# A graph network block with routed experts: another order of tiles and pieces, and expert results scattered to the rows of their tokens

### What is the reference?

```python
xn = layernorm(x)                                   # x: 3125 x 256, edges: 50000, sorted by dst
def gin(h, W1, b1, W2, b2, eps, gamma, beta):       # three layers
    agg = segment_sum(h[src], dst)
    z = (1 + eps) * h + agg
    return relu(layer_norm(relu(z @ W1 + b1) @ W2 + b2 + h, gamma, beta))
def mix(xn):                                        # linear attention and an MLP of 768
    q, k, v = split(xn @ w_qkv + b_qkv)
    xf = q @ softmax((k * scale).T @ v)             # 4 heads of 64
    y = xn + xf
    return y + gelu(layernorm(y) @ w_fc1 + b_fc1) @ w_fc2 + b_fc2
x = x + gin3(xn) + mix(xn)
tokens = layernorm(x)
probs = softmax(tokens @ router_w.T)                # 8 experts, the best 2, weights normed
moe = tokens
for e in range(8):
    moe += combine[:, e] * (gelu(tokens @ w1[e] + b1[e]) @ w2[e] + b2[e])
return x + moe
```

### Which lines change?

1. x and dst are loaded as 120 and 5 rows, where one DMA took 125; dst comes earlier.
2. The low halves of the first features (`low`) move from the loop of the first norms to that of the mix branch. The counts of edges below each tile are all made within the attention's chain, and the windows start at tile 2 (`T_WIN`).
3. Layers 1 and 2 take 48 turns each, some with two pieces; the tiles' own work comes in runs of four turns.
4. The areas of sorted rows are filled with zeros from SBUF and with numbers of spare rows. Each token row carries its row number in a 257th column (N is added for its second place).
5. Each unit reads that column as an index, and GpSimd scatters its results to `y_dram`, row of the token, or of the token plus N. There are 12 result buffers (6 before). Each tile then comes back with two plain loads (120 and 5 rows).
6. The residual and the normalized token are joined by ScalarE (`x * (1 + rs) - mean * rs`), where GpSimd added two tiles. SyncE's order of loads and stores changes with it.

```diff
-    XS = 6
+    XS, YS = 6, 12
-        DENSE = 8 * NC
-        AT = [0, NT + 4, NT + 4 + DENSE]
-        FIRST = [[t + 9 for t in range(NT)]] + [[AT[l] + (12 + t if t < 4 else 8 + 2 * t) for t in range(NT)] for l in (1, 2)]
-        UNIT_AT = AT[2] + DENSE + 1
+        DENSE = 8 * NC - 8
+        AT = [0, NT + 6, NT + 6 + DENSE]
+        FIRST = [[t + 9 for t in range(NT)]] + [[AT[l] + (8 + t if t < 8 else min(4 + 8 * (t // 4) + t % 4, DENSE))
+                                                 for t in range(NT)] for l in (1, 2)]
+        UNIT_AT = AT[2] + DENSE + 2
-        PIECES = [(c, f, a) for h in range(2) for c in range(2) for f in range(KD) for a in (2 * h, 2 * h + 1)]
-        PIECES += [(c, f, a) for c in range(2, NC) for f in range(KD) for a in range(4)]
+        PIECES = [[(c, f, 0), (c, f, 1)] for c in range(2) for f in range(KD)]
+        PIECES += [[(c, f, a)] for c in range(2) for f in range(KD) for a in (2, 3)]
+        PIECES += [[(c, f, a)] for c in range(2, NC - 1) for f in range(KD) for a in range(4)]
+        PIECES += [[(NC - 1, f, a), (NC - 1, f, a + 1)] for f in range(KD) for a in (0, 2)]
-        T_WIN = 8
+        T_WIN = 2
+        WIDE = 120
             def load_x(first, count, nth):
-                sp.dma_start(x_all[:, first:first + count, :],
-                             x[first * P:(first + count) * P, :].rearrange("(t p) d -> p t d", p=P)).then_inc(x_ld[nth], 16)
+                rows = x[first * P:(first + count) * P, :].rearrange("(t p) d -> p t d", p=P)
+                for r in (slice(0, WIDE), slice(WIDE, P)):
+                    sp.dma_start(x_all[r, first:first + count, :], rows[r, :, :]).then_inc(x_ld[nth], 16)
...
-            for area in xs_drams:
-                for r in range(0, area.shape[0], N):
-                    w = min(N, area.shape[0] - r)
-                    sp.dma_start(area[r:r + w, :], x[0:w, :]).then_inc(u_fill, 16)
+            sp.wait_ge(u_zero, 2)
+            for area, first, n in zip(xs_drams, unit_base, UNITS):
+                rows = area.rearrange("(q p) d -> p q d", p=128)
+                sp.dma_start(rows[:, :, 0:D], zeros.rearrange("p (a d) -> p a d", a=1).broadcast_to([128, n, D])).then_inc(u_fill, 16)
+                sp.dma_start(rows[:, :, D:D + 1], spare[:, first:first + n].rearrange("p (q a) -> p q a", a=1)).then_inc(u_fill, 16)
...
-            def store_unit(q):
-                sp.wait_ge(u_y, q + 1)
-                sp.dma_start(unit_rows(ys_drams, q), ys[:, q % XS, :]).then_inc(u_st[q % XS], 16)
...
+            def load_results(t):
+                g = group_of[t]
+                if t == GROUPS[g][0]:
+                    for i in range(YS):
+                        last = unit_base[g] + UNITS[g] - 1
+                        sp.wait_ge(u_st[i], 16 * ((last - i) // YS + 1))
+                if t >= 4:
+                    sp.wait_ge(y_acc, t - 3)
+                for r in (slice(0, WIDE), slice(WIDE, P)):
+                    sp.dma_start(yg[r, t % 4, :, :], y_rows[t * P + r.start:t * P + r.stop, :, :]).then_inc(y_ld[t % 4], 16)
+
+            def store_out(t):
                 sp.wait_ge(y_acc, t + 1)
-                sp.dma_start(out[tile_cols(t), :], hrow[:, t, 0:D]).then_inc(x_out, 16)
+                sp.dma_start(out[tile_cols(t), :], x_all[:, t, :]).then_inc(x_out, 16)
+
+            beside = {}
+            for t in range(GROUPS[0][1]):
+                beside.setdefault(unit_base[1] + 8 + t * (UNITS[1] - 8) // GROUPS[0][1], []).append(t)
+            for q in range(NUNIT):
+                load_unit(q)
+                for t in beside.get(q, []):
+                    load_results(t)
+            for t in range(GROUPS[1][0], NT):
+                load_results(t)
+                store_out(t - GROUPS[1][0])
+            for t in range(GROUPS[1][1], NT):
+                store_out(t)
# VectorE
-            for i in range(NT + 4):
-                for fn, lag in ((stats, 0), (norm, 2), (aggr, 0), (low, 4)):
+            for i in range(NT + 2):
+                for fn, lag in ((stats, 0), (norm, 2), (aggr, 0)):
-            count_below(8)
+            count_below(16)
...
-            count_below(2)
+            count_below(8)
...
-            count_below(4)
...
-                for fn, lag in ((mix_out, 9), (mix_norm, 3), (mix_pre, 1), (starts, 1), (below, 0), (convert, 5), (tables, 7)):
+                for fn, lag in ((mix_out, 9), (mix_norm, 3), (mix_pre, 1), (starts, 1), (below, 0), (low, 2), (convert, 5), (tables, 7)):
...
                 slot[q] = dve.value_load(units[0:1, g, q - unit_base[g]:q - unit_base[g] + 1], min_val=0, max_val=X - 1)
+                dve.wait_ge(u_ld[q % XS], 16 * (q // XS + 1))
+                if q >= YS:
+                    dve.wait_ge(u_st[q % YS], 16 * (q // YS))
+                elif q == 0:
+                    dve.wait_ge(a_add, 2 * NC * KD)
+                v.tensor_copy(to[:, q % YS:q % YS + 1], xs[:, q % XS, D:D + 1]).then_inc(u_to, 1)
...
# ScalarE
+            def tok_acc(t):
+                act.wait_ge(t_c, group_of[t] + 1)
+                a.activation(x_all[:, t, :], x_all[:, t, :], ACT.Identity, bias=c0[:, t:t + 1], scale=c1[:, t:t + 1]).then_inc(t_acc, 1)
# GpSimd
-            def tok_acc(t):
-                pool.wait_ge(t_t, t + 1)
-                g.tensor_tensor(hrow[:, t, 0:D], hrow[:, t, 0:D], tok[:, t, :], ALU.add).then_inc(t_acc, 1)
-
-            def gather(t):
...
+            def unit_out(q):
+                pool.wait_ge(u_y, q + 1)
+                g.indirect_dma_start(out=y_dram, out_offset=bass.IndirectOffsetOnAxis(ap=to[:, q % YS:q % YS + 1], axis=0),
+                                     in_=ys[:, q % YS, :], in_offset=None).then_inc(u_st[q % YS], 16)
+
+            def second_place(n):
+                first, tiles = GROUPS[n]
+                pool.wait_ge(u_sc[n], 16 * tiles)
+                ids = tok[:, first:first + tiles, D:D + 1]
+                mark(g.tensor_scalar(ids, ids, float(N), None, ALU.add))
...
-                some_scatters(3 if turn < SHORT else 1, turn)
+                some_scatters(2, turn)
...
             second_weight(1)
-            for t in range(GROUPS[1][0], NT):
-                for k in range(2):
-                    scatter(t, k)
-            for t in range(NT):
-                tok_acc(t)
-            for t in range(NT):
-                gather(t)
+            second = [(t, k) for k in range(2) for t in range(GROUPS[1][0], NT)]
+            for n, (t, k) in enumerate(second):
+                if n == GROUPS[1][1]:
+                    for q in range(2):
+                        unit_out(out_units)
+                        out_units += 1
+                    second_place(1)
+                scatter(t, k)
+                if n % 2:
+                    unit_out(out_units)
+                    out_units += 1
+            for q in range(out_units, NUNIT):
+                unit_out(q)
```

More of the change, by code:

```diff
@@ L106, in graph_block_kernel @@
         tokens = sb("tokens", [128, NT * D])
-        work = sb("work", [128, 4348])
-        small = sb("small", [128, 330])
+        work = sb("work", [128, 4104])
+        small = sb("small", [128, 325])
         def carve(area, at=0, end=None):
@@ L138, in graph_block_kernel @@
         st2 = take(P, 2, 6)
-        mv2 = take(P, 2, 2)
+        mv2 = take(P, NT, 2)
         ve2 = take(P, 2)
-        rs2 = take(P, 2)
+        rs2 = take(P, NT)
         nb = take(P, 2)
@@ L183, in graph_block_kernel @@
         iota_q = take(1, QM)
-        unit_e = take(1, QM)
-        units = take(1, len(GROUPS), QM, dt=i32)
         TM = max(TOKEN_GROUPS)
@@ L195, in graph_block_kernel @@
         assert 4 * TM * X <= 4 * P and free + X * X + 4 * X <= 4 * P
+        take = carve(zT[:, 0, 4 * P:8 * P])
+        lead = take(P, NT)
+        expd = take(P, NT)
+        wrec = take(P, NT)
+        wts = take(P, 2, NT)
+        posf = take(P, 2, NT)
+        pos = take(P, 2, NT, dt=i32)
+        unit_e = take(1, QM)
+        units = take(1, len(GROUPS), QM, dt=i32)
+        c0 = take(P, NT)
+        c1 = take(P, NT)
         take = carve(arena)
@@ L272, in graph_block_kernel @@
         OHR = take(128, KW, NI, dt=fp16)
+        zeros = arena[:, TABLE:TABLE + D]
+        spare = arena[:, TABLE + D:TABLE + D + NUNIT]
         WALL = TABLE + HS - X * UW
@@ L278, in graph_block_kernel @@
         take = carve(arena, 0, WALL)
-        xs = take(128, XS, D)
+        xs = take(128, XS, D + 1)
         xT = take(128, 2, KD, 128)
@@ L282, in graph_block_kernel @@
         wcur = take(128, 3, UW)
-        ys = take(128, XS, D)
+        ys = take(128, YS, D)
+        to = take(128, YS, dt=i32)
         yg = take(P, 4, 2, D)
@@ L360, in units_due, with pieces_due @@
             return list(range(first, first + UNITS_A_TURN)) if turn < TURNS - 1 else list(range(first, NUNIT + 4))
-        PIECES = [(c, f, a) for h in range(2) for c in range(2) for f in range(KD) for a in (2 * h, 2 * h + 1)]
```

(113 more changed lines are left out.)

41 lines of the change are left out of this document (17 added, 24 removed).

### What does the profiler show before the change?

How to read it: one execution, slowest core, us unless ns; L and a number is a source line. 1 busy time by engine, 2 the same in 40 slices (tenths; PEclk the granted TensorE clock), 3 DMA queues, 4 the chain that set the end, 5 groups by cost and what they waited for, 6 DMA issues and landing times.

```text
span 1257.2 us, 20782 instructions
## 1 busy us (share of the span) xinstructions
PE 1041.6 (83%) x7252; PEld 792.2 (63%) x7252; DVE 660.3 (53%) x1553; ACT 360.0 (29%) x1077; POOL 482.6 (38%) x724
## 2 busy tenths in 40 slices
PE   3879999968988888897899998999997656999840
PEld 2738999946777777784465555555554455888730
DVE  2766222389988888622474333235555334556633
ACT  1403333224444545522021122112110112444410
POOL 2428554000133433334242223223224752685735
PEclk9858999967999999999899999999998876899985
DMA  4410110071000000020000000400000213555634
GB/s 126 136 58 2 13 44 21 22 243 46 2 1 2 1 2 1 1 89 22 22 1 1 1 1 1 121 10 1 2 1 16 60 52 108 160 155 154 182 110 130
DMA packets 71601, 66.60 MB, mean 53 GB/s; under 512 B 26498, under 2 KB 67806, under 8 KB 71319
## 3 DMA queue, kind: packets, MB, share of 16 engines
q1 hardware_dynamic: 58695, 52.30, 13.7%
q0 software_dynamic: 12800, 12.92, 4.1%
HBM read 40.70 MB, written 32.78 MB: 58 GB/s over the span
## 4 chain that ended last, share of the span: by engine, by line
PE 65%; DVE 15%; POOL 8%; issue 5%; DMA 3%; ACT 2%; SPq 1%; POOLq 0%; DVEq 0%
PE bank L783 14%; PE bank L759 10%; PE bank L699 5%; PE bank L814 5%; PE bank L707 5%; PE bank L888 5%; PE bank L899 4%; PE bank L800 3%; PE bank L742 3%; POOL small L1824 2%; POOL xs_rows L1941 2%; DVE tokens L1254 2%; DVE work L1290 2%; DVE small L1294 2%; PE bank L681 2%
## 5 line engine op out<-in xcount | busy, mean ns | idle before, releaser
L1823 POOL TENSOR_SCALAR small<-small 125x1 f32<-125x1 f32 x150 | 43.6, 291 | 507.2 <-DVE small L1295 393.9
L759 PE MATMUL bank<-arena,HsA 125*128 125x250 fp8e4 (+1 forms) x1300 | 161.8, 266 | 0.0
L783 PE MATMUL bank<-arena 125*128 125x500 fp8e4 (+1 forms) x700 | 148.0, 364 | 0.0
L783 PE MATMUL bank<-arena,HsA 125*128 125x500 fp8e4 (+1 forms) x700 | 147.3, 365 | 0.0
L1691 ACT ACTIVATE arena<-bank 125x500 fp8e4<-125x500 f32 (+1 forms) x175 | 94.9, 546 | 121.0 <-PE bank L742 120.8
L759 PEld LDWEIGHTS bank<-arena,HsA 125*128 125x128 f16 x1300 | 116.3, 97 | 11.0
L783 PEld LDWEIGHTS bank<-arena,HsA 125*128 125x128 f16 x700 | 67.5, 104 | 67.6 <-issue 6.6
L783 PEld LDWEIGHTS bank<-arena 125*128 125x128 f16 x700 | 66.6, 100 | 67.7 <-issue 7.5
L1290 DVE TENSOR_TENSOR work<-bank,rows_area 125x256 f32<-125x256 f32 x75 | 31.9, 425 | 144.9 <-PE bank L814 143.6
L1254 DVE TENSOR_TENSOR tokens<-tokens 128x1024 f16<-128x1024 f16 x150 | 104.3, 721 | 3.3 <-PE bank L742 3.1
L1713 ACT ACTIVATE rows_area<-work 125x256 f32<-125x256 f32 x75 | 31.3, 417 | 253.6 <-DVE work L1302 230.3
(11 more groups left out here) (250 smaller groups left out, 1807.6 us busy)
## 6 DMA issues: line engine op xcount, KB each, us to landing
arena<-xs_rows SPq DMA_DIRECT2D x64, 128.0 KB, 3.1
ys_rows<-arena SPq DMA_DIRECT2D x64, 128.0 KB, 3.1
xs_rows<-in_x SPq DMA_DIRECT2D x2, 3125.0 KB, 21.1
arena<-in_L_ffn_w SPq DMA_DIRECT2D x16, 256.0 KB, 3.4
h_rows<-rows_area SPq DMA_DIRECT2D x5, 625.0 KB
acc_rows<-tokens SPq DMA_DIRECT2D x5, 625.0 KB
tokens<-acc_rows SPq DMA_DIRECT2D x5, 625.0 KB
out_x<-rows_area SPq DMA_DIRECT2D x25, 125.0 KB
```

What stands on the lines that cost most here:

```text
L759: ins = mm(bank[4 + f][:, 0:w * P], lhsT=HsA[:, i, part, f * 128:(f + 1) * 128], rhs=table[:, at:at + w, i, :], start=(i == 0 and part == ...
L783: ins = mm(bank[b][:, 0:w * P], lhsT=hs_of(l)[:, i, part, f * 128:(f + 1) * 128], rhs=table[:, 4 * c:4 * c + w, i, :], start=(i == 0 and p ...
```

### How fast was the old version?

| | |
|---|---|
| three runs | 1259.33, 1261.14, 1263.57 us |
| the profiled execution | 1259.05 us, span 1257.2 us, mean granted clock 0.913 |
| TensorE, VectorE, ScalarE, GpSimd busy | 1041.6, 660.3, 360.0, 482.6 us |
| layer 2's last tiles, 1000 to 1060 us | TensorE busy 36.22 us, clock 0.67 |
| the units, about 1056 to 1210 us | TensorE busy, 64 units |
| behind the last unit, 1220 to 1258 us | TensorE 0.00, VectorE 10.73, GpSimd 23.05 us |

### What was predicted before the run?

The prediction saw the front waiting for x, TensorE's turns limiting layers 1 and 2, and GpSimd's transfers and output stores limiting units and end. Its terms, -20 -3 -10 +12 -6 = -27, gave 1234 us, range 1212 to 1254 us.

### Did it help?

The kernel now needs 4.1% less time.

| | before | after |
|---|---|---|
| median of four runs | 1261.74 us | 1211.12 us |
| ratio, 95% interval | | 0.9592, 0.9554 to 0.9631 |
| span of the profiled execution, mean granted clock | 1257.2 us, 0.913 | 1208.0 us, 0.917 |
| TensorE busy | 1041.6 us | 1039.1 us |

The change takes 50.6 us away; 27 were forecast, and 1211.12 lies under the range. TensorE does the same work: its busy time falls by 2.5 us, the span by 49.2 us, so nearly all of the gain is time in which TensorE had stood idle.

What follows compares the result with a forecast made beforehand.

Steps and rivals of the forecast that it cites:

- A faster load of x, 20 us less: At the front, x split in 120 and 5 rows moves at the weights' pace; tiles end near 37 us, not 57.4: 20 us less.
- Low halves and counts moved, 3 us less: Low halves and counts of edges, moved to where TensorE and VectorE have gaps, give 3 us more gain.
- Layers 1 and 2, 10 us less: TensorE does the same work in fewer turns; doubled pieces fill the gap behind layer 1: 10 us less.
- Units held back by the result buffers, 12 us more: While GpSimd scatters group 1, 53 us, twelve result buffers fill and units 20 to 25 wait: 12 us more.
- The end, 6 us less: Behind the last unit, plain loads replace gathers, but 25 output stores need 27 us: about 41 us, not 47, 6 less.
- The scattered results as a whole: At units and end, scattering results costs 12 us in stalled units and gains 6 us behind the last unit.

### Why was the prediction wrong?

The main cause of the result is one that the prediction did not hold at all: VectorE's order in the turns in which the table of edge counts is built. Its sum has no term for this stage, which became 27.5 us shorter. Before, VectorE took up the first layer's sum of MLP and residual (`pre_ln`) ahead of the fourth of seven comparisons. That sum waits for TensorE's product of the same turn, and TensorE's next counts wait for the comparison behind it. Each engine waited for the other once a turn, and TensorE lost 33.0 us in 21 waits. These are the two lines; they are not in the list of changes, nor in the diff as it is cut above:

```diff
-                for t in due(0, turn - 1):
-                    pre_ln(0, t)
                 if 0 <= t0 < NT:
                     places(t0, 3)
                 if 0 <= t0 < NT:
                     places(t0, 4)
+                for t in due(0, turn - 1):
+                    pre_ln(0, t)
```

With this one step moved behind the fifth comparison, and nothing else, the kernel before went from 1263.2 to 1238.46 us; with it put back alone, the kernel after went from 1211.12 to 1235.24 us. That is 24 of the 50.6 us. TensorE's granted clock in the stage was 0.99 in all four kernels, so it is no matter of the clock.

Without these 24.1 us the change would have given 26.5, close to the 27 that were forecast. That is luck and no support for the other terms, as they missed in both directions.

Point by point:

- **A faster load of x, 20 us less.** The mechanism was right and the term was too large. Split in 120 and 5 rows, x moved at some 230 GB/s, not 120, and the norms ended 13.9 us earlier. With x and dst loaded by one DMA of 125 rows each the kernel took 1223.93 us, 12.8 us more. Two things made the term too large. x was there at 20.4 us, where 11 to 13 us were forecast for it. And the forecast had tiles leave one behind the other from 8 us on, while in both kernels VectorE takes up the ninth tile only when all of x has landed: TensorE was busy 7.31 of the 10 us up to 20 us, had done six tiles by then, and needed 22.3 us for the other 19 (21.18 to 43.49). The Trainium skill, page "DMA: Bandwidth & Descriptors", section "Why a DMA increments its semaphore by 16 and not by 1", says that a DMA uses the largest number of engines up to 16 that divides the outermost dimension on both of its sides. By that rule 125 rows go to 5 engines and 120 to 15; the trace agrees, with three tenths and nine tenths of the engines' time used.
- **Low halves and counts moved, 3 us less.** Wrong in sign, as far as is known; these moves were not run alone. In the kernel after with x and dst loaded as before, the mix branch ended 6.2 us later than in the kernel before, 0.9 of which stand also in a kernel that has only the scattered results. Sixteen counts of about 0.6 us stand in a row in the attention's chain, and eight more behind them; VectorE makes its next copy for TensorE only behind them, so this was no gap.
- **Layers 1 and 2, 10 us less.** Right in sign, too small. The two layers became 27.6 us shorter. With the old 56 turns of one piece each the kernel took 1227.64 us, so the order of turns is worth 16.5 us. The scattered results alone, with the old turns, made the same stretch 10.7 us shorter. Of these, 4.4 us fall in layer 1, where TensorE's busy time fell from 200.2 to 196.1 us for the same work and the granted clock was 0.98, not 0.95; GpSimd scatters no tokens there in either kernel. What raised the clock stays open. For the 6.3 us in layer 2 one candidate is that GpSimd takes two scatters a turn, not three; it was not tried.
- **Units held back by the result buffers, 12 us more.** Right in kind and about half in size: the units took 6.4 us more. GpSimd's 22 scatters of the second group and the 13 results among them took 53.3 us (1013.74 to 1067.02), the 53 us that were forecast. But in 53 us at 2.4 us each 22 units are made, 13 results leave, and 12 buffers hold the other 9, so the forecast's own numbers give no stall. There was one, of units 23 to 25 and not of 20 to 25, with 6.8 us of waits: VectorE takes a unit's row numbers two units ahead, and for that the unit's buffer must be free already; a buffer is free only when its result has landed, 2.9 us after its issue in the median; and the units came 2.2 us apart there, not 2.4. The first unit also came 8.8 us later, with 8.5 us of TensorE's wait for the first group's rows, which no term held.
- **The end, 6 us less.** It became 1.7 us shorter, 46.6 us where 41 were forecast. The reason was seen, 25 stores at 120 GB/s behind the units, but its length was taken too short. With these stores split in 120 and 5 rows as well, the kernel took 1200.56 us, 10.6 us less.
- **The scattered results as a whole** were forecast as a loss of 6 us (12 at the units, 6 gained at the end). Alone they took 1263.28 us against 1262.38 us, ratio 1.0008 (0.9972 to 1.0043): nothing, as the 10.7 us in the layers make up for the losses at the units.

The runs come near the whole: 24.1 for VectorE's order, 16.5 for the turns and 12.8 for the loads are 53.4 us, and the change gave 50.6. The low halves and counts, which cost 5 to 6 us, the scattered results and a later place of ScalarE's normed step in the table's turns are in what is left; they were not taken apart further.

The step of the prediction that failed is therefore that it put the table stage at nothing. The whole diff has `pre_ln` moved behind two comparisons, and the page of the profile before has this row for its line (busy us, mean ns, then idle us in front of it and what ended them):

```profile
L1290 DVE TENSOR_TENSOR work<-bank,rows_area 125x256 f32<-125x256 f32 x75 | 31.9, 425 | 144.9 <-PE bank L814 143.6
```

VectorE's idle time of 144.9 us (44.1 of them in the table stage) is no cost by itself, as VectorE was not the busiest engine. But one more question, what TensorE was waiting for in that stage, had its answer in TensorE's 33.0 us of waits for VectorE's comparisons.

### What carries over to other kernels?

When a diff moves a step within one engine's program, look at what that step waits for and at who waits for the steps behind it; a short wait of the busiest engine for the other one, once a turn, is the sign (here at most 1.8 us each, 33.0 us in all). Read the waits of the busiest engine stage by stage before pricing the parts that take most lines of the diff. And look at the DMA share beside the GB/s: 120 GB/s at three tenths was here a transfer of 125 rows, and 120 and 5 rows used nine tenths, for the load at the start; for the stores at the end the same split gave 10.6 us.

### What did the runs show of the hardware?

- GpSimd's indirect transfer of 128 result rows of 1024 B to HBM took 1057 ns of its time in the mean of 64 (median 990 ns); the scatters of 125 token rows of 1028 B in the same kernel took 1265 ns in the mean of 50 (median 1203 ns), and the gathers of 125 rows of 1024 B in the kernel before 1305 ns (median 1221 ns). The transfers with more rows were the shorter ones; what makes the difference was not tried. Back to back they followed each other 0.30 us apart.
- Stores of 125 rows moved at 114 to 121 GB/s with three tenths of the DMA engines' time used, behind the last unit, and the 120 GB/s of the loads of x before had the same share. Split in 120 and 5 rows, the 25 stores and the loads beside them took 33.3 us behind the last result, not 45.4.
- SyncE issued 30 stores one behind the other in 11.48 us, 0.38 us each.
